# Stream 1's router exponential taken from tanh among the silus, its routing spread over expert tiles 2 to 19, and a new order of the attention stages and first expert tiles

### What is the reference?

```python
h = tok(x)                       # conv 2x2, projections, softmax attention, 144 tokens of 64 per image
h = h + scan(layernorm(h))       # complex linear recurrence
h = h + ffn(layernorm(h))        # below
...
def ffn(x):
    h = rmsnorm(x, ln1_w)
    q, k, v = heads(h @ wq.T), heads(h @ wk.T), heads(h @ wv.T)   # 4 query, 2 key/value heads, rotary
    att = softmax(causal(q @ k.T / 4))
    x = x + (att @ v) @ wo.T
    flat = rmsnorm(x, ln2_w)
    probs = softmax(flat @ router_w.T)                 # 8 experts
    tp, ti = top_k(probs, 2)
    tp = tp / (sum(tp) + 1e-09)
    weights = sum(tp[..., None] * one_hot(ti, 8))
    for e in range(8):
        hh = silu(flat @ w1[e].T) * (flat @ w3[e].T)
        out = out + weights[:, e:e + 1] * (hh @ w2[e].T)
    return x + out
```

### Which lines change?

Stream 1's exponential is replaced by `t = tanh(l / 2)` on ScalarE and three VectorE steps that make `e = 1 / (0.5 - 0.5 t) - 1`, which equals `exp(l)`. It moves from ahead of `silu(0)` to behind `silu(6)`. Stream 1's route steps 0 to 17 now stand in tiles 2 to 19, where steps 0 and 1 stood ahead of the tiles and steps 2 to 17 in tiles 0 to 15. The first four silus, three gates and four tiles' first products become part of the hand-ordered lists, and all four engines' lists for the attention stages are put in another order; the same steps are done.

```diff
+        s_th = Lane("s_th", 3)
...
                 def router_exp(st):
                     act.wait_ge(s_tk[st].sem, s_tk[st].at(r, 2))
-                    A(re[st][:, :, :], rl[st][:, :, :], ACT.Exp).then_inc(s_re.sem, 1)
+                    if st:
+                        A(re[st][:, :, :], rl[st][:, :, :], ACT.Tanh, scale=0.5).then_inc(s_re.sem, 1)
+                    else:
+                        A(re[st][:, :, :], rl[st][:, :, :], ACT.Exp).then_inc(s_re.sem, 1)
...
# ScalarE's list, end of attention and first tiles
                 root(3, 3, rstd)
-                weights_high(0, 0)
-                weights_out(0)
-                router_exp(1)
-
                 silu(0)
                 silu(1)
-                for n in range(2, N):
+                silu(2)
+                weights_high(0, 0)
+                silu(3)
+                weights_out(0)
+
+                for n in range(4, N):
                     silu(n)
-                    if n < 2 + CH and r + 1 < ROUNDS:
-                        tap0(r + 1, n - 2)
+                    if n == 6:
+                        router_exp(1)
+                    if n < 4 + CH and r + 1 < ROUNDS:
+                        tap0(r + 1, n - 4)
...
# VectorE's steps
                     elif j == 12:
-                        dve.wait_ge(s_re.sem, s_re.at(r, 1, st))
+                        if st:
+                            dve.wait_ge(s_th.sem, s_th.at(r, 3))
+                        else:
+                            dve.wait_ge(s_re.sem, s_re.at(r, 1))
                         ins = V.tensor_tensor(rest, e, first_, ALU.mult)
...
+                def exponents(k):
+                    e = re[1][:, :, :]
+                    if k == 0:
+                        dve.wait_ge(s_re.sem, s_re.at(r, 1, 1))
+                        V.tensor_scalar(e, e, -0.5, 0.5, ALU.mult, ALU.add).then_inc(s_th.sem, 1)
+                    elif k == 1:
+                        dve.wait_ge(s_th.sem, s_th.at(r, 1))
+                        V.reciprocal(e, e).then_inc(s_th.sem, 1)
+                    else:
+                        dve.wait_ge(s_th.sem, s_th.at(r, 2))
+                        V.tensor_scalar(e, e, -1.0, None, ALU.add).then_inc(s_th.sem, 1)
...
# VectorE's list, end of attention and first tiles
                 scale(3, flat, 1)
+                attn2_values(1, 3)
                 route(0, 0)
                 route(0, 1)
                 route(0, 2)
                 route(0, 3)
+                inputs_low(0, 0)
                 route(0, 4)
+                inputs_low(0, 1)
+                residual(1, 3)
                 route(0, 5)
+                scale(3, flat, 2)
                 route(0, 6)
-                inputs_low(0, 0)
                 route(0, 7)
-                attn2_values(1, 3)
+                inputs_low(0, 2)
                 route(0, 8)
-                inputs_low(0, 1)
-                inputs_low(0, 2)
                 route(0, 9)
                 route(0, 10)
-                residual(1, 3)
                 route(0, 11)
+                scale(3, flat, 3)
                 route(0, 12)
                 route(0, 13)
                 route(0, 14)
+                gate(0)
                 route(0, 15)
+                gate(1)
                 route(0, 16)
                 route(0, 17)
-                scale(3, flat, 2)
-                scale(3, flat, 3)
+                gate(2)
                 weights_low(0, 0)
-                route(1, 0)
-                route(1, 1)
-
-                gate(0)
-                gate(1)
+
                 for n in range(N):
-                    if n >= 2:
+                    if n >= 3:
                         gate(n)
...
-                    if n < TOPK - 1:
-                        route(1, 2 + n)
+                    if 2 <= n < TOPK + 3:
+                        route(1, n - 2)
+                    if 10 <= n < 13:
+                        exponents(n - 10)
...
# TensorE's list, end of attention and first tiles
                 doubled(0, 2)
+                project2(1, 3)
                 first_products(0)
-                var(3, 2)
-                project2(1, 3)
+                var(3, 3)
                 first_products(1)
-                var(3, 3)
+                router(1)
+                first_products(2)
+                first_products(3)
                 weights_rows(0, 0)
-                router(1)
                 broadcast(0)
...
# and the attention stages of ScalarE, VectorE, TensorE and GpSimd in another order, for example on VectorE:
                 attn1_max(0, 3)
+                attn1_max(1, 1)
                 attn1_weights(0, 2)
+                attn1_max(0, 4)
                 attn1_weights(1, 0)
-                attn1_max(0, 4)
                 attn1_weights(0, 3)
-                attn1_max(1, 1)
```

More of the change, by code:

```diff
@@ L510, in _ @@
                 rotated(0, 1)
+                tail_queries(0)
                 rotated(1, 0)
@@ L725, in _ @@
                 attn1_exp(1, 2)
+                attn1_out(1, 1)
+                attn1_exp(1, 3)
+                attn1_out(0, 4)
                 attn1_exp(0, 6)
[L727 to L731, removed]
                 attn1_out(1, 2)
                 attn1_exp(1, 4)
-                attn1_out(0, 6)
-                square(0, 0)
+                attn1_exp(0, 7)
+                attn1_out(0, 5)
                 attn1_exp(1, 5)
                 attn1_out(1, 3)
-                attn1_out(0, 7)
+                square(0, 0)
+                attn1_out(0, 6)
                 log(0, 0, 0, rstd, 0, 1.0)
                 root(0, 0, rstd)
+                attn1_out(0, 7)
                 attn1_exp(1, 6)
@@ L744, in _ @@
                 attn1_exp(1, 7)
+                attn1_out(1, 5)
                 log(0, 0, 1, rstd, 0, 1.0)
-                attn1_out(1, 5)
                 square(0, 2)
+                root(0, 1, rstd)
                 attn1_out(1, 6)
-                root(0, 1, rstd)
                 log(0, 0, 2, rstd, 0, 1.0)
@@ L776, in _ @@
                 attn2_exp(1, 0)
+                attn2_out(0, 2)
                 attn2_exp(0, 4)
-                attn2_out(0, 2)
                 attn2_exp(1, 1)
                 attn2_out(1, 0)
+                attn2_exp(1, 2)
                 attn2_exp(0, 5)
-                attn2_exp(1, 2)
                 attn2_out(0, 3)
+                attn2_out(1, 1)
+                attn2_out(0, 4)
+                attn2_exp(1, 3)
                 attn2_exp(0, 6)
-                attn2_out(0, 4)
-                attn2_out(1, 1)
@@ L787, in _ @@
-                attn2_exp(1, 3)
+                attn2_out(1, 2)
+                attn2_exp(1, 4)
                 attn2_out(0, 5)
+                attn2_out(1, 3)
                 attn2_exp(0, 7)
+                attn2_exp(1, 5)
                 attn2_exp(0, 8)
                 attn2_out(0, 6)
-                attn2_out(1, 2)
-                attn2_exp(1, 4)
+                attn2_exp(1, 6)
+                attn2_out(1, 4)
                 attn2_exp(0, 9)
-                attn2_exp(1, 5)
-                attn2_out(1, 3)
@@ L797, in _ @@
                 attn2_out(0, 7)
+                attn2_out(1, 5)
+                attn2_exp(1, 7)
+                attn2_out(0, 8)
+                attn2_out(1, 6)
+                attn2_exp(1, 8)
                 attn2_exp(0, 10)
-                attn2_out(0, 8)
-                attn2_out(1, 4)
-                attn2_exp(1, 6)
                 attn2_out(0, 9)
                 attn2_exp(0, 11)
-                attn2_out(1, 5)
-                attn2_exp(1, 7)
+                attn2_out(1, 7)
+                square(3, 0)
@@ L818, in _ @@
                 attn2_out(1, 9)
+                root(3, 0, rstd)
+                square(3, 1)
+                attn2_out(1, 10)
+                square(3, 2)
                 log(3, 3, 1, rstd, 1, 1.0)
-                root(3, 0, rstd)
                 root(3, 1, rstd)
-                attn2_out(1, 10)
+                attn2_out(1, 11)
+                log(3, 3, 2, rstd, 1, 1.0)
                 inputs_high(0, 0)
-                square(3, 2)
-                attn2_out(1, 11)
                 inputs_high(0, 1)
@@ L827, in _ @@
                 router_exp(0)
+                root(3, 2, rstd)
                 inputs_high(0, 2)
-                log(3, 3, 2, rstd, 1, 1.0)
-                root(3, 2, rstd)
                 square(3, 3)
@@ L1166, in _ @@
                 attn1_max(1, 2)
+                attn1_weights(1, 1)
+                attn1_max(1, 3)
+                attn1_max(0, 6)
                 attn1_weights(0, 4)
-                attn1_weights(1, 1)
-                attn1_max(0, 6)
                 attn1_weights(0, 5)
-                attn1_max(1, 3)
                 attn1_max(0, 7)
+                attn1_weights(1, 2)
                 attn1_close(0, 1)
-                attn1_weights(1, 2)
                 attn1_max(1, 4)
+                attn1_weights(1, 3)
                 attn1_weights(0, 6)
-                attn1_weights(1, 3)
```

(236 more changed lines are left out.)

30 lines of the change are left out of this document (12 added, 18 removed).

### What did one profiled run look like?

How to read it: one execution, slowest core, us unless ns; L and a number is a source line. 1 busy time by engine, 2 the same in 40 slices (tenths; PEclk the granted TensorE clock), 3 DMA queues, 4 the chain that set the end, 5 groups by cost and what they waited for, 6 DMA issues and landing times. The chain is left out here.

```text
span 921.1 us, 15930 instructions
## 1 busy us (share of the span) xinstructions
PE 823.7 (89%) x5278; PEld 588.0 (64%) x5278; DVE 768.4 (83%) x1728; ACT 516.2 (56%) x1630; POOL 220.3 (24%) x257
## 2 busy tenths in 40 slices
PE   1988998899997899799999699979999879988997
PEld 1655565777764655677776455668776555557785
DVE  7688887899879788799978888889996888878986
ACT  5644784644483587544457367654446536854443
POOL 8135201223105500122201530022320352012222
PEclk9998998899998999799999999989999899998999
DMA  5000000000100000000010000000000000000000
GB/s 197 2 1 1 1 1 1 1 1 14 26 15 1 1 1 1 1 1 1 15 39 2 0 1 1 1 1 1 15 1 14 2 0 1 1 1 1 1 15 14
DMA packets 11601, 9.09 MB, mean 10 GB/s; under 512 B 9856, under 2 KB 10112, under 8 KB 11520
## 3 DMA queue, kind: packets, MB, share of 16 engines
q1 hardware_dynamic: 11520, 8.08, 3.2%
HBM read 5.72 MB, written 2.36 MB: 9 GB/s over the span
## 5 line engine op out<-in xcount | busy, mean ns | idle before, releaser
L706 ACT ACTIVATE sg<-PS 128x384 f32<-128x384 f32 x264 | 129.1, 491 | 167.1 <-PE PS L1622 163.8
L1139 DVE TENSOR_TENSOR tg<-sg,PS 128x384 f32<-128x384 f32 x264 | 143.3, 548 | 23.9 <-ACT sg L706 20.0
L528 POOL TENSOR_TENSOR km<-tg,km 128x384 f32<-128x384 f32 x88 | 88.9, 1011 | 265.4 <-DVE tg L1139 265.4
L1148 DVE TENSOR_TENSOR km<-tg,km 128x384 f32<-128x384 f32 x176 | 120.9, 687 | 5.9
L1621 PE MATMUL PS<-xs,w1h 128*128 128x384 f32 x264 | 103.2, 391 | 11.4 <-ACT sg L706 10.2
L658 ACT ACTIVATE t<-PS,ex 128x128 f32<-128x128 f32 x256 | 91.4, 392 | 31.0 <-DVE ex L1019 25.5
L1636 PE MATMUL PS<-km,w2t 128*64 128x192 f32 x1056 | 105.3, 335 | 0.2 <-DVE km L1148 0.2
L1625 PE MATMUL PS<-xs,w3h 128*128 128x384 f32 x264 | 94.5, 358 | 1.6 <-DVE tg L1139 1.6
L1622 PE MATMUL PS<-xs,w1l 128*128 128x384 f32 x264 | 91.0, 345 | 0.0
L1626 PE MATMUL PS<-xs,w3l 128*128 128x384 f32 x264 | 90.7, 344 | 0.0
L1636 PEld LDWEIGHTS PS<-km,w2t 128*64 128x64 f32 x1056 | 68.0, 136 | 28.5 <-issue 21.0
(11 more groups left out here) (200 smaller groups left out, 1810.6 us busy)
## 6 DMA issues: line engine op xcount, KB each, us to landing
img<-in_x_dram SPq DMA_DIRECT2D x8, 288.0 KB, 3.8
out_dram<-ot SPq DMA_DIRECT2D x16, 144.0 KB, 2.5
km<-in_up_dram SPq DMA_DIRECT2D x2, 704.0 KB, 8.8
wt<-in_small_dram SPq DMA_DIRECT2D x1, 704.0 KB, 7.4
cst<-in_consts_dram SPq DMA_DIRECT2D x1, 544.0 KB, 5.4
w2t<-in_down_dram SPq DMA_DIRECT2D x1, 352.0 KB, 9.4
km<-in_small_dram SPq DMA_DIRECT2D x1, 192.0 KB, 6.0
km<-in_experts_dram SPq DMA_DIRECT2D x1, 64.0 KB, 7.1
```

The costliest lines, as they stand in the source:

```text
L528: nc.gpsimd.tensor_tensor(hh[:, n % HH], tg[:, n % 3], wbs[:, c % 2], ALU.mult).then_inc(s_hp.sem, 1)
L706: A(sg[:, n % 2], PS[:, n % 2, 0:CW], ACT.Silu).then_inc(s_sg.sem, 1)
L1139: V.tensor_tensor(tg[:, n % 3], sg[:, n % 2], PS[:, 2 + n % 2, 0:CW], ALU.mult).then_inc(s_tg.sem, 1)
L1148: V.tensor_tensor(hh[:, n % HH], tg[:, n % 3], wbs[:, c % 2], ALU.mult).then_inc(s_hd.sem, 1)
```

### How fast was the old version?

| | |
|---|---|
| time before, median of 3 runs | 922.4 us (919.69 to 925.18) |
| the profiled execution's own time | 923.02 us |
| its span in the profile | 921.1 us |
| TensorE matmul busy | 823.7 us (89%) |
| VectorE busy | 768.4 us (83%) |
| ScalarE busy | 516.2 us (56%) |
| GpSimd busy | 220.3 us (24%) |
| mean granted clock of TensorE | 0.96 |

### Faster or slower?

New time over old: 0.9763, so faster.

The changed kernel takes 899.0 us (median of 4 runs, 896.92 to 901.56) against 921.12 us before: ratio 0.9763, 95% interval 0.9743 to 0.9783, a gain of 22 us. The forecast was 914.0 us, with a range of 901 to 926.

What follows compares the result with a forecast made beforehand. The prediction took VectorE to bound the stretch from attention's end to the first tiles; 1.4 us a round there plus 0.7 from the attention order, over four rounds, made 8.4 us, so 922.4 - 8.4 = 914.0 us, range 901 to 926.

Steps and rivals of the forecast that it cites:

- VectorE bounds the first tiles: From attention's end to the first tiles everything waits for VectorE, busy 25.28 of the first 26.00 us of tiles.
- The three waits: VectorE's waits ahead of its first gate: weight rows 0.70 us, router's logits 0.95, first silu 2.46; mostly to go.
- Two microseconds of new waiting for the weight chain: Stream 0's weights pass TensorE, ScalarE, VectorE and broadcast with little to fill VectorE before the first weigh: 2 us lost.
- Three added VectorE steps: Steps added on VectorE where it has no slack, sized like route steps at 0.25 us each: 0.75 us a round lost.
- Sum for the tiles: VectorE's 4.11 us of waits, less 2.0 of new waiting and 0.75 of added steps, gives 1.4 us a round gained.
- The reordered attention: At the attention's end, stream 1's last residual and root may come earlier: 0.7 us a round gained, an estimate.
- The way to the other side: Reordered, strictly ordered attention lists stall each other by 3.5 us a round, giving 930.8 us; chance of slower 0.17.

### Why the kernel became faster by 22 us, and where the prediction of 914.0 us went wrong

The main cause is the new order of the attention stages together with the new order in which they end. The two alone, with the old exponential and the old first tiles, take 900.7 us, 20.7 us less than before and nearly all of the 22. In that kernel the first gate comes 6.6, 4.1, 4.5 and 5.6 us earlier in the four rounds, 20.8 us in all, and the tiles take as long as before. Neither order gives this by itself: the new attention order alone takes 914.1 us (7.2 faster), and the new end alone 930.6 us (9.2 slower).

The times that follow are those of the second round, from its start. The new attention order brings stream 1 forward, so that the second attention's exponentials end at 107.0 us instead of 113.5. With the old end stream 1's last transposes and values stand behind stream 0's router, which still waits for its norm, and the early stream 1 waits with it: its last values step ends at 121.8 us, against 122.3 in the kernel before, and over the four rounds it comes 0.5 to 5.1 us earlier. With the new end it ends at 115.1, and over the four rounds 7.2 to 9.4 us earlier. Where stream 1 is not early, the same new end makes the router wait for it: the router starts at 123.2 us instead of 117.1, and 1.3 to 3.4 us late in the other rounds.

The steps of the prediction, one by one:

- VectorE bounds the first tiles, and what can be won is its idle time ahead of the first gate, 4.11 us a round. The three waits are read rightly, but that VectorE alone bounds the tiles is not: TensorE was busy 25.56 of the same 26.00 us, to VectorE's 25.28, and over all tiles of the round 86.84 of 88.5 us, to VectorE's 81.75. Nor was 4.11 us the limit, since the attention can end earlier. The silu table is now loaded at once behind the last root, and the first gate comes 10.7 us earlier in the second round (122.9 instead of 133.6), 4.1 of it by the new attention and its end alone. The other 6.6 us are lost again: the first tile's weighing, which needs stream 0's weights, starts at 129.9 us instead of 131.2, and the eleventh gate at 142.0 instead of 141.9.
- Two microseconds of new waiting for the weight chain, an estimate: too small. The waits behind the early gates are 1.08 us for the third tile's products, 1.81 for the weight row and 1.37 for the broadcast, 4.26 in all. TensorE ran this chain at a granted clock of 0.50 in three of four rounds, but it ran at 0.50 in the same place with the old first tiles too, so this does not tell the two apart.
- Three added VectorE steps at 0.25 us each: too small. They take 0.20, 0.74 and 0.20 us; the reciprocal over 96x96 elements is three times a comparison or a product of the same size. The Trainium skill, "VectorE: DVE Perf Modes", section "First, the fixed hardware budget", has reciprocal as an iterated divide with a repeat count of 8 where an add needs one slice; this case's trace agrees that it costs more, 738 ns against about 250 ns, a factor of three at this size.
- Sum for the tiles: 4.11 - 2.0 - 0.75 = +1.4 us a round was forecast, and 4.11 - 4.26 - 1.14 = -1.3 us follows from the measured terms. The chip says about zero: without the tanh, the early silus and the moved routing the kernel takes 900.7 us instead of 899.0, and the intervals of the two ratios overlap. So the part that the forecast of a gain rested on gave next to nothing, and that the kernel became faster, as forecast, came from the other part.
- The reordered attention, put at 0.7 us a round with no row behind it: this is the step that failed. With the new order at its end it is worth 20.7 / 4 = 5.2 us a round. It was treated as a small remainder, while it was by far the largest part of the diff. The rows that would have sized a part of it were in the trace of the kernel before: the first score of the second attention follows VectorE's mask products 1.9 us late there, because the last queries stand ahead of it and wait 0.63 us for a norm; after the change it follows in 0.1 us.
- The way to the other side, lists that stall each other: it did not happen to the whole, but parts of the change do cost time. Of six kernels with a part of the change, three were slower than the kernel before: the new end alone by 9.2 us, the new end with the new tiles by 8.6, and the new order of the second attention's inside alone by 6.4.

What stays open: the new order of the attention up to the entry of its second half alone takes 912.3 us (9.0 faster), and from there to its end alone 927.7 us (6.4 slower). How the latter would do with the new end and the old front was not tried, so how much of the remaining gain of 11.6 us (912.3 to 900.7) belongs to each is not told apart. Nor was the change at the tiles tried with the new attention and its old end. TensorE's granted clock in the scan stretch was 0.87, 0.94 and 0.82 in the last three rounds before, and 1.00 in all of them after, with that stretch 26.3 us in the second round instead of 26.9 to 29.1. But the mean clock alone does not set its length: with the new attention and end alone it was 0.94 in the second round, and the stretch took 26.4 us, where it took 28.5 at 0.94 before, with the fall at a later place in it. How much of the shorter stretch is the clock's and how much the order's was not isolated.

### What carries over to other kernels?

Where each engine executes a fixed list, an order is worth what it is worth only with the order behind it: advancing one stream pays when the place where the streams meet lets it through, and the same meeting order is a loss when that stream is late. So size a reordering as a whole, by the stretch from stage to stage in the trace, and do not put it down as a small remainder because it adds no instruction. A step moved ahead of a wait moves the wait behind it unless something else fills the time: the early silus brought the first gate 6.6 us forward in the second round (122.9 us instead of 129.5), and the eleventh came no earlier (142.0 and 141.9).

### What did the runs show of the hardware?

- Tanh ran among silus with no table load before or after it (0.27 us, and four loads of 1283 ns at the silus in the whole kernel, one a round, as before). The Trainium skill, "ScalarE activation tables: per-element evaluation and per-set limits", section "What a function is on this engine", says that two functions in one set need no switch; the trace agrees if silu and tanh share one.
- Around the start of the tiles TensorE's granted clock fell to 0.50, its lower level of 1.2 GHz, in every round of the kernel before and of the changed one. In the changed kernel it stayed there from 151.7 to 155.0 us in the first round and from 366.8 to 380.2 in the second, with the same instructions in the same order; in the kernel before it was 0.50 from 379.1 to 389.2 us in its second round. The lines below are of the windows view of the changed kernel, second round, columns as above. TensorE had been busy 1.59 of the 3.00 us before the fall. At 1.2 GHz a matmul of 384 columns follows the last in 0.32 us instead of 0.17. From the first gate to the last the first round took 87.6 us and the second 89.9.

```profile
363.00:366.00 3.00, 1.59 (x6) 0.82 (x6) 2.80 (x8) 2.28 (x4) 1.13 (x1) 1.00 0.00 0
366.00:369.00 3.00, 2.59 (x15) 2.59 (x16) 2.68 (x10) 0.82 (x2) 0.00 (x0) 0.61 0.00 0
369.00:372.00 3.00, 2.71 (x11) 2.16 (x9) 0.56 (x1) 0.75 (x2) 0.00 (x0) 0.50 0.00 0
...
381.00:384.00 3.00, 3.00 (x26) 2.32 (x25) 2.25 (x6) 2.78 (x7) 1.02 (x1) 1.00 0.00 0
```
